# Transposing node features of a two-layer graph network by DMA instead of on TensorE

### Which function is being tuned?

```python
def layer(h, params):                       # h: (128, 64, 384), twice, with its own weights
    u = jnp.einsum('bid,bjd->bij', h, h) / temper
    a = jax.nn.softmax(u, axis=-1)
    delta = a * adjacency_matrix
    attn = delta / (jnp.sum(delta, axis=-1, keepdims=True) + 1e-10)
    hl = h @ wl.T + b_l
    hs = h @ ws.T + b_s
    hr = h @ wr.T + b_r
    diag_a = jnp.diagonal(attn, axis1=1, axis2=2)
    ctx = (jnp.einsum('bij,bjd->bid', attn * upper, hl) + diag_a[..., None] * hs
           + jnp.einsum('bij,bjd->bid', attn * lower, hr))
    o = (ctx - mean) / jnp.sqrt(var + LN_EPS) * g + beta
    return (jax.nn.relu(o), None)

x = x + gnn(layernorm(x), adj, ...)         # two layers
x = x + ffn(layernorm(x), w_in, g_in, w_out, g_out)
```

### What was edited?

The six transposes of each layer and tile, the copy by ScalarE and the two waits that passed `turn` between them are taken out. In their place SyncE issues one DMA transpose for each layer and tile, from `hrow` to `hT`, on the queue that also loads x and stores results. Its steps are no longer a loop but written out. In each step the transpose of layer 1 is issued first, and that of layer 0 after the loads of x and the adjacency; both stand behind the first loads of all weights in SyncE's order.

```diff
+            def turn_h(layer, t):
+                sp.wait_ge(n0_lo if layer == 0 else h2_lo, t.count())
+                if t.back(1).exists():
+                    sp.wait_ge(valued[layer], t.back(1).count(3))
+                sp.dma_start_transpose(hT[layer][:, :, :, :].rearrange("p a c i -> p (a c) i"),
+                                       hrow[layer][:, :, :].rearrange("p a n -> p (a n)")).then_inc(hT_in[layer], 16)
+
             def step(t):
                 new, old = t.back(-2), t.back(4)
+                if t.back(1).exists():
+                    turn_h(1, t.back(1))
                 if new.exists() and new.back(RING).exists():
                     sp.wait_ge(bias_zero, 1)
                     sp.wait_ge(x2_done, new.back(RING).count())
                     load(new)
+                if t.back(-1).exists():
+                    turn_h(0, t.back(-1))
                 if old.exists():
...
-            steps(sp, step)
+            for s in range(-1, tiles + 4):
+                step(Tile(0, s, tiles))
...
-            def evacuate_hT(layer, t):
-                act.wait_ge(turned[layer], t.count())
-                if t.back(1).exists():
-                    act.wait_ge(valued[layer], t.back(1).count(3))
-                act.activation(hT[layer][:, :, :, :], hT_ps, ACT.Copy).then_inc(hT_done[layer], 1)
...
-            def transpose_h(layer, t):
-                if layer == 0:
-                    pe.wait_ge(n0_lo, t.count())
-                    wait_first(pe, (hT_done[1], t.back(2), 1, 1), (hT_done[0], t.back(1), 1, 1))
-                else:
-                    pe.wait_ge(h2_lo, t.count())
-                    wait_first(pe, (yT_done, t.back(3), 1, 1), (hT_done[0], t.back(-1), 1, 1),
-                               (hT_done[1], t.back(1), 1, 1))
-                for part in range(2):
-                    for c in range(KC):
-                        last = pe.transpose(hT_ps[:, part, c, :],
-                                            hrow[layer][:, part, c * P:(c + 1) * P], ident[:, :])
-                last.then_inc(turned[layer], 1)
-
             def scores(layer, t):
-                pe.wait_ge(hT_done[layer], t.count())
+                pe.wait_ge(hT_in[layer], t.count(16))
...
-                on(b, transpose_h, 1)
                 on(d, project, 1)
...
-                on(n, transpose_h, 0)
```

More of the change, by code:

```diff
@@ L161, in build @@
         up_ps = ctx.enter_context(nc.psum_tensor("up_ps", [P, HALF], f32))
-        hT_ps = turn[:, 0:D].bitcast(f16).rearrange("p (a c i) -> p a c i", a=2, c=KC)
         yT_ps = turn[:, :].bitcast(f16).rearrange("p (c i) -> p c i", c=HC)
@@ L201, in build @@
             "stat", "var", "rstd", "z", "hi", "lo"))
-        turned = per_layer("turned")
-        hT_done = per_layer("hT_done")
+        hT_in = per_layer("hT_in")
         scored = per_layer("scored")
@@ L377, in first_lo @@
                 if t.back(1).exists():
-                    pool.wait_ge(turned[0], t.back(1).count())
+                    pool.wait_ge(hT_in[0], t.back(1).count(16))
                 pool.tensor_tensor(hrow[0][:, LO, :], z0[:, :], hrow[0][:, HI, :],
@@ L538, in first_hi @@
                 if t.back(1).exists():
-                    act.wait_ge(turned[0], t.back(1).count())
+                    act.wait_ge(hT_in[0], t.back(1).count(16))
                     act.wait_ge(n0_lo, t.back(1).count())
                 act.activation(hrow[0][:, HI, :], z0[:, :], ACT.Copy).then_inc(n0_hi, 1)
-            def evacuate_hT(layer, t):
-                act.wait_ge(turned[layer], t.count())
-                if t.back(1).exists():
-                    act.wait_ge(valued[layer], t.back(1).count(3))
-                act.activation(hT[layer][:, :, :, :], hT_ps, ACT.Copy).then_inc(hT_done[layer], 1)
             def exp(layer, t):
@@ L574, in second_hi @@
                 if t.back(1).exists():
-                    act.wait_ge(turned[1], t.back(1).count())
+                    act.wait_ge(hT_in[1], t.back(1).count(16))
                 act.activation(hrow[1][:, HI, :], co[0][:, :], ACT.Relu).then_inc(h2_hi, 1)
@@ L637, in step @@
                 on(a, self_value, 0)
-                on(b, evacuate_hT, 1)
                 if t.is_first(1):
@@ L659, in step @@
                 on(c, evacuate_qT)
-                on(n, evacuate_hT, 0)
                 on(b, self_value, 1)
@@ L797, in transpose_y @@
                 pe.wait_ge(yq_done, t.count())
-                wait_first(pe, (hT_done[0], t.back(-4), 1, 1), (hT_done[1], t.back(-2), 1, 1),
-                           (yT_done, t.back(1), 1, 1))
+                wait_first(pe, (yT_done, t.back(1), 1, 1))
                 for c in range(HC):
```

### Where does the old version spend its time?

How to read it: one execution, slowest core, us unless ns; L and a number is a source line. 1 busy time by engine, 2 the same in 40 slices (tenths; PEclk the granted TensorE clock), 3 DMA queues, 4 the chain that set the end, 5 groups by cost and what they waited for, 6 DMA issues and landing times.

```text
span 1374.2 us, 32826 instructions
## 1 busy us (share of the span) xinstructions
PE 1190.4 (87%) x9920; PEld 685.6 (50%) x9920; DVE 1210.6 (88%) x3756; ACT 811.5 (59%) x1567; POOL 958.8 (70%) x1749
## 2 busy tenths in 40 slices
PE   3555899999999999999999999999999999999984
PEld 1223555555555555555555555555555555555542
DVE  6455999999999999999999999999999999999974
ACT  2454666656656665666566556655666566656653
POOL 2244777777777777777777777777777777777763
PEclk9778999999999999999999999999999999999996
DMA  8000000000000000000000000000000000000000
GB/s 320 1 8 7 26 14 26 27 26 12 25 25 25 12 25 25 21 17 25 25 17 21 25 25 12 25 25 25 12 25 25 25 12 25 25 25 13 20 12 18
DMA packets 29562, 37.84 MB, mean 28 GB/s; under 512 B 11504, under 2 KB 28016, under 8 KB 29264
## 3 DMA queue, kind: packets, MB, share of 16 engines
q1 hardware_dynamic: 29520, 37.34, 8.4%
HBM read 24.74 MB, written 12.58 MB: 27 GB/s over the span
## 4 chain that ended last, share of the span: by engine, by line
POOL 50%; issue 26%; DVE 17%; PE 3%; ACT 3%; DVEq 1%; POOLq 1%; ACTq 0%
POOL co L410 8%; POOL cg L407 7%; POOL yg L431 5%; POOL sm L383 4%; POOL x L420 4%; POOL sm L369 4%; POOL sc L369 4%; POOL hrow L415 3%; DVE cx L1011 3%; POOL hrow L379 2%; POOL sy L369 2%; POOL s L369 2%; POOL keep L383 2%; POOL sm L401 1%; DVE sy L1094 1%
## 5 line engine op out<-in xcount | busy, mean ns | idle before, releaser
L748 PE MATMUL bank<-wg,hT 128*128 128x384 f16 x3456 | 621.6, 329 | 0.0
L748 PEld LDWEIGHTS bank<-wg,hT 128*128 128x128 f16 x3456 | 319.2, 98 | 220.3 <-issue 40.2
L431 POOL TENSOR_TENSOR yg<-y,gout 128x512 f32<-128x512 f32 x128 | 165.6, 1294 | 8.0 <-DVE y L1083 8.0
L768 PE MATMUL bank<-hv,attT 128*128 128x384 f16 x768 | 147.7, 329 | 1.9 <-DVE attT L1003 1.9
L410 POOL TENSOR_TENSOR co<-cg,lnb 128x384 f32<-128x384 f32 x128 | 139.2, 1087 | 10.0
L554 ACT ACTIVATE ex<-small,sm 128x64 f32<-128x64 f32 x128 | 39.9, 312 | 179.5 <-DVE sm L954 178.1
L547 ACT ACTIVATE hT<-turn 128x768 f16<-128x768 f16 x128 | 103.4, 808 | 70.3 <-PE turn L702 70.3
L756 PE MATMUL small<-ident,att 128*128 128x128 f16 x256 | 36.2, 223 | 124.2 <-DVE att L991 124.2
L996 DVE TENSOR_TENSOR hv<-bank,hv 128x384 f16<-128x384 f32 x256 | 140.8, 550 | 2.7 <-ACT hv L561 0.4
L369 POOL TENSOR_TENSOR sc<-sc,m_half 128x1 f32<-128x1 f32 x64 | 55.3, 865 | 123.9 <-DVE sc L1041 123.9
L407 POOL TENSOR_TENSOR cg<-cn,lnw 128x384 f32<-128x384 f32 x128 | 127.7, 998 | 6.0 <-DVE cn L1027 4.0
(11 more groups left out here) (120 smaller groups left out, 2681.1 us busy)
## 6 DMA issues: line engine op xcount, KB each, us to landing
xr<-x SPq DMA_DIRECT2D x64, 192.0 KB, 2.3
out<-res SPq DMA_DIRECT2D x64, 192.0 KB, 1.9
stage_gcn<-w_gcn SPq DMA_DIRECT2D x6, 576.0 KB, 6.7
stage_in<-w_in SPq DMA_DIRECT2D x1, 3072.0 KB, 16.1
adjr<-adj SPq DMA_DIRECT2D x64, 32.0 KB, 2.0
stage_gcn<-w_out SPq DMA_DIRECT2D x1, 1536.0 KB, 6.5
gout<-g_out SPq DMA_DIRECT2D x1, 512.0 KB, 9.9
lnw<-ln_w SPq DMA_DIRECT2D x1, 384.0 KB, 9.2
```

The costliest lines, as they stand in the source:

```text
L431: pool.tensor_tensor(yg[:, cols], y[:, cols], gout[:, cols], ALU.mult).then_inc(yg_done, 1)
L748: last = pe.matmul(bank[kind][:, 0:D], hT[layer][:, a, c, :], wg[:, layer, b, kind, c, :], start=False, stop=(n == 3 * KC - 1))
L768: last = pe.matmul(dst, attT[layer][:, kind, a, :], hv[layer][:, kind, b, :], start=(kind == UP and (a, b) == (HI, HI)), stop=(kind == LOW ...
```

### How fast was the old version?

| what | value |
|---|---|
| measured time, median of 3 (lowest to highest) | 1377.0 us (1376.3 to 1378.76) |
| profiled execution, its span | 1374.2 us |
| busy share of the span: VectorE, TensorE, GpSimd, ScalarE | 88%, 87%, 70%, 59% |
| busy in the stretch from 400 to 800 us: VectorE, TensorE, GpSimd, ScalarE | 375.06, 368.55, 302.29, 244.66 us |
| one step: gate product of VectorE (L1074) starts at 702.21 us, the next at 721.95 us | 19.74 us |
| six transposes of one layer on TensorE (L702), in the stretch from 700 to 722 us | 0.50 us |
| TensorE waiting for the attention weights of VectorE (L991), 400 to 1200 us | 61.4 us in 41 waits |
| GpSimd, ends of L379 and of L420 in the step that starts at 700 us | 718.64, 719.59 us |
| DMA: x load of 192 KB, store of 192 KB, w_out of 1536 KB, issue to landing | 2.3, 1.9, 6.5 us |
| DMA engines busy over the span, first fortieth of it | 80% |

### What happened to the run time?

New time over old: 0.985, so faster.

The changed kernel took 1357.57 us (median of 4, 1354.65 to 1360.14) against 1377.88 us before: a ratio of 0.985, 95% interval 0.9835 to 0.9866. The profiled execution's span fell from 1374.2 to 1356.0 us.

The account below looks back on a forecast made before the run. The prediction took VectorE's fixed order to bound the step: 1377 - 24 (wait for the tanh) + 9 (start) = 1362 us, and with a little more from TensorE's shorter step 1360 us, range 1335 to 1390 us.

Parts of the forecast that it names:

- VectorE's fixed order sets the step: Full step of 19.74 us: VectorE busy 94%, TensorE 92% yet waiting 1.5 us for VectorE's attention weights.
- the removed 2.6 us a step: Each step: 1.0 us of transposes leave TensorE and 1.62 us of copies leave ScalarE, mostly falling into waiting time.
- The DMA has room: Each step: from possible transpose start to scores, 8.5 us for layer 1, 10 us for layer 0; a transpose needs 3 to 6.
- The strongest way to the other side: DMA queue: at 12 us a transpose, two need 24 us a step, giving about 1650 us; slower by over 0.2%: 0.25.
- The start, as forecast: Pipeline fill: first transpose queues behind w_out, scores come at some 34 us, VectorE took them at 25.4; about 9 us lost.
- little more: Full steps: a possible further gain from TensorE's shorter step, taking the sum from 1362 to 1360 us.
- first term: Full steps: VectorE's 0.42 us wait for ScalarE's tanh behind layer 1's copy all but vanishes; about 0.4 us each, 24 us.

### Why was the prediction right, and where its sum was not?

Below, the 60 full steps run from tile 0's to tile 60's second gate product on VectorE; the start lies ahead of them, the end behind them.

**The main cause, as forecast: VectorE no longer waits for the tanh.** The prediction said that VectorE's fixed order sets the step, and that one piece of the removed work lies on its path: ScalarE's copy of layer 1, behind which the tanh stands, for which VectorE waited 0.42 us a step. With the DMA transpose for layer 1 alone the 28.7 us of that wait shrank to 3.4 us over the whole execution, and the 60 full steps fell from 1185.84 to 1165.66 us, 0.34 us each. With the DMA transpose for layer 0 alone they did not fall (1188.17 us). The forecast of 0.4 us a step, 24 us in all, was somewhat high for this term: it measured 20.2 us.

**Relief of TensorE and ScalarE alone was worth nothing, but the work had to leave its place.** The prediction put most of the removed 2.6 us a step down to idle time. That held: layer 0's half, moved to the DMA alone, brought nothing. It did not say whether the same gain can be had by order alone; it could not, by the one order that was tried. With all transposes kept on TensorE, but the projection and tanh put ahead of layer 1's transposes and copy, the wait for the tanh went as well, and the kernel took 1377.0 us as before: the scores of layer 1 then waited for the copy (13.8 us in 41 waits), and VectorE gave back within the step what it had gained there (0.29 us gained, 0.33 us lost in the one that was read). The DMA takes the work out of the row that leads to both.

**The DMA has room, as forecast.** The estimate of 3 to 6 us for one transpose was too long; it took 2.8 us from issue to landing, and its scores ran 8.15 us (layer 1) and 9.78 us (layer 0) after the issue. The strongest way to the other side, a queue of transposes that sets the step, did not happen. The Trainium skill, "Advanced Engine Details and Errata", section "X-Bar Transpose (TRN2)", says that transposing DMAs are as fast as regular ones; the trace nearly agrees, with 2.8 us beside 2.3 us for a load of the same 192 KB.

**The start, as forecast: 9 us lost.** The first transpose stood behind the weight loads on its queue; the chain of waits has 8.21 us for it. Tile 0's gate product came 9.28 us later. With only that transpose issued ahead of the two gain vectors and the feed-forward weights, it came 0.13 us later than before the change, and the kernel took 1346.77 us, of whose gain of 10.8 us the start has 9.15.

**The step that failed: the source of the rest.** The prediction gave the "little more" to TensorE's shorter step, and it said that only what shortens one of VectorE's waits counts. The full steps gained 30.15 us, 10 us more than the tanh explains; TensorE's shorter step has no part in it, and what got shorter was an operation of VectorE, not a wait. In one step of four a VectorE operation of 64 columns (0.27 or 0.98 us) came ahead of a GpSimd operation that otherwise held it up, because ScalarE's copy of the normalized rows, and so GpSimd, started later than before. With ScalarE's waits put in another order the copy started sooner, the operation was slow in every step, and the full steps took 1164.73 us, no better than with layer 1 alone, though TensorE and ScalarE did as little work as in the changed kernel. With GpSimd made to wait for it, it was fast in every step, and the kernel took 1312.85 us; there the next VectorE operation fell from over 1.0 to 0.34 us too, so these 45 us are not the price of one operation.

Why ScalarE came later is open. Before the change its copy started 0.03 us after VectorE's rows were ready, with the same order of waits and TensorE's signal in the place of the DMA's. After it, that held only for the first nine and the last three tiles, whose steps are written out in ScalarE's program. For the 52 tiles between, which run in a loop of four steps a pass, it started 0.16 to 0.17 us after the rows, and in the last step of each pass 0.24 to 0.25 us (0.46 once): only these are late enough to let VectorE go first. With layer 0 alone by DMA it was 0.16 to 0.17 us in the whole loop, and VectorE's operation stayed slow.

**A term that was missing: 2.5 us at the end.** From tile 60 to tile 63 the changed kernel took 50.18 us, the kernel before 47.65 us. The stretch between the last two gate products (length, TensorE busy, granted clock, DMA share, GB/s), before and then after:

```profile
1346.80:1360.20 13.40, 6.99 (x31) 0.75 0.00 0
```
```profile
1327.50:1341.80 14.30, 7.81 (x31) 0.64 0.03 11
```

It lost 0.9 us. TensorE spent more of it at the lower of its two clock levels, 1.2 GHz in place of 2.4: three matmuls of the last gate projection took 1.49 us after and 0.81 us before. Ahead of this tile it had idled for 6.78 us after and 4.43 us before. The step ahead of it lost the other 1.7 us (18.32 us after, 16.65 us before), at the same mean granted clock (0.91 and 0.90). There the lower level met other matmuls after the change, those ahead of the attention weights that VectorE waits for (five of them took 1.81 us in place of 0.98), and VectorE waited 1.40 us in place of 0.39. The other runs lost nothing at the end, or 1.35 us (with the first transpose issued early). That it follows from where the last tiles happen to stand is a guess; no run took it by itself.

In sum: -20.2 (tanh) -10 (order of the two operations) +9.3 (start) +2.5 (end) = -18.4 us; the profiled spans differ by 18.2 us. The predicted 1360 us lay 2.4 us from the measured 1357.57 us, and that is luck in part: the gain of 10 us, for which the sum had only a "little more" of 2 us and another source, was set off by a first term that was 3.8 us too high and a loss of 2.5 us at the end that it didn't have.

### What carries over to other kernels?

Moving work to the DMA paid here mainly by the one wait that it ended on the engine that sets the step, not by the busy time that it removed: ask of each piece who waits right behind it, and whether it can be put elsewhere without someone else waiting. A transfer that joins a queue also joins its line: here the first one belonged ahead of the bulk loads of the feed-forward weights (10.8 us, 9.15 of them in the start). And where VectorE sets the step, look for short operations with two very different durations, and at what GpSimd starts beside them; one wait that put them in order was worth 45 us, more than twice the whole change. The kernel before has the same two slow operations in every step (0.95 and 1.1 us), so that this gain may not need the change at all; no run tried the wait there.

### What was not expected of the hardware?

- A VectorE operation of 64 columns took 0.27 us or 0.94 to 0.99 us, by whether it or a GpSimd operation on 384 columns started first: slow with its start 0.02 us behind GpSimd's (712.77 and 712.75 us), fast with it 0.07 us ahead (674.62 and 674.69 us). The Trainium skill, "SBUF — State Buffer", section "Who interferes with whom", says that a VectorE instruction with two inputs in SBUF contends with a GpSimd instruction that reads SBUF, as the two engines share a pair of ports by an exclusive lock. This case's trace agrees in the slow case: VectorE's operation ends at 713.75 us, 0.09 us behind GpSimd's at 713.66 us. In the fast case GpSimd's took 0.98 us in place of 0.91 us.
- The order of ScalarE's waits moved the start of its copy of the normalized rows, though the rows came last of what it waits for. In the loop of its program the copy started 0.16 to 0.25 us after them (0.46 once) with the wait for them put first, and 0.03 to 0.04 us with it put last. In the kernel before, with TensorE's signal in place of the DMA's, it started 0.03 us after them in the first order too, so the order alone is not the cause.
- The 128 transposes raised the packets of the DMA from 29,562 to 131,962 and the bytes from 37.84 to 63.01 MB, and loads of x still landed in 2.3 us; stores took 2.1 us in place of 1.9.
